# Four small reorderings in a fused scan, feed-forward and normalisation kernel: a weight loaded earlier, a wait dropped, a row sum and an Abs moved

## The chip, the cores and the metric

The kernel runs on one NeuronCore of a Trainium2 chip. The metric is device time in microseconds (us) of one execution, the median of several. Five engines work beside each other and meet only at semaphores: TensorE (PE, with its weight loads as PEld), VectorE (DVE), ScalarE (ACT), GpSimd (POOL) and SyncE (SP), which here only issues transfers (DMA). An engine works through its own instructions in the order in which the program has them; an instruction that waits holds back everything behind it on its engine.

## The reference, cut to what matters

`x` is 32 sequences of 512 steps with 256 features, in float32. A gated input goes through a linear scan, is added to `x` and normalised; then comes a feed-forward part whose activations and weights are rounded to a 4-bit grid in blocks of 16, again added and normalised.

```
u   = gelu(x @ W_u.T + b_u) * sigmoid(x @ W_g.T + b_g)
uB  = u @ Bm
s_t = s_{t-1} @ A.T + uB_t ;  y_t = s_t @ Cm.T + D
x1  = layernorm(x + y)
xq  = fp4(x1)                              # blocks of 16, grid 0 .5 1 1.5 2 3 4 6
h   = silu(xq @ fp4(w_gate).T) * (xq @ fp4(w_up).T)
out = layernorm(x1 + fp4(h) @ fp4(w_down).T)
```

## The kernel before, in words

The time axis is cut into 16 chunks of 32 steps per sequence, which gives 512 columns (sequence and chunk) that are scanned beside each other; the chunks' carries are put in later. Matmuls are done in a split form: each operand is kept as a high part (`..._hi`, the rounded value) and a low part (`..._lo`, what is left), and three products are summed (high by high, high by low, low by high).

There are three blocks, one after the other, and in each the order on every engine is written out by hand.

`scan_block` goes over 16 pairs of steps. SP issues, in order, the loads of the five weights, of the input steps and of the feed-forward weights, all on one queue. `weight(i, w)` is one transfer of 256 KB; `load_squares(j, ...)` brings input step j in four transfers of 128 KB whose contiguous pieces are 64 numbers long. On PE `turn_weight` transposes a weight; ACT keeps its high part, DVE its low part. For the first input step DVE works in this order: low part of `W_u`, low part of `W_g`, then `x_turn`, which transposes input step 0 (a wait for its four transfers), then the low half of that; ACT takes the high part in `first_split`. Then PE's `project(0)` begins with the matmuls `bank<-x_hi,wu_hi`, and before it PE has transposed `W_u`, `W_g` and `Bm`. `project(j)` waits for the low part of step j (`x_lo_ready`) and is twelve matmuls for each half. In `body(1, ...)` PE also had a wait on `w_kept`, ACT's copies of the first input product (`keep_w`), ahead of `project(3)`.

`carry_block` combines the chunks and turns the feed-forward weights.

`tile_block` goes over 128 tiles of 128 rows, software-pipelined: in one iteration (the middle tile `mid`) `new` is four tiles ahead, `quant` three, `nxt` one ahead, `prev` one behind, `old` two, `late` three and `done` four. For one tile: PE projects the states (`project`), DVE adds the row and sums it (`add_row`, which also releases `r1_ready`), ACT squares it, POOL makes mean and factor (`norm_ready`), ACT normalises; then come scaling, rounding, transposing (`x_q`, `xT_hi`, `xT_lo`), the two inner products (`inner_product`), Silu on ACT, the product h on DVE, and h's own rounding: DVE scales (`h_scaled`), ACT takes its magnitude (`h_mag`, an Abs written into `h_q`), DVE rounds twice (the lines of `round_up` and `round_back`), POOL scales back (`h_q_ready`), PE transposes h into two banks (`turned_b`, `turned_a`), ACT keeps the high parts (`hT_hi`, two instructions), PE subtracts them (`minus_ident`), ACT keeps the low parts (`hT_lo`, two instructions), and PE does the down product (`wdT_hi`, `wdT_lo`, `wd_tail`). In the first iterations there is one buffer for h, so Silu of the next tile waits for `h_grid_ready`. A tile in the prologue or the epilogue has `fixed` set, so its rules can differ from those of the loop. With the tiles counted from 0, `quant` is no longer live from the iteration with middle tile 125 on; of these iterations the four with middle tiles 125 to 128 still have a `prev`, and the ones behind them only finish.

## Time and profile before

| what | value |
|---|---|
| median of 3 runs | 1510.93 us (1510.59 to 1512.22) |
| the profiled execution's own time | 1508.18 us |
| its span, first to last instruction | 1506.4 us |
| PE busy | 1465.8 us (97%) |
| DVE busy | 1255.4 us (83%) |
| ACT busy | 925.5 us (61%) |
| POOL busy | 688.7 us (46%) |
| mean granted TensorE clock | 0.996 |

The span is shorter than the execution's own time by 1.8 us, which lies before the first and behind the last instruction. A matmul's end is modelled, so that matmuls which follow each other overlap in the rows; the distance between their starts is what one costs. Where a row ends in brackets, the engine stood idle for so many us before it, and the name is what the profile holds to have ended that. A wait on several semaphores is put down to one of them only.

### The profile page before, as it was taken

How to read it: one execution, taken by the hardware profiler on the slowest of the kernel's cores; microseconds unless marked ns; L12 is line 12 of the kernel's file. 1: busy time of each engine (PE TensorE's matmuls, PEld its weight loads, DVE VectorE, ACT ScalarE, POOL GpSimd, SP SyncE). 2: the span in 40 equal slices, each digit the busy share in tenths (PEclk: the TensorE clock that was granted, in tenths of full speed). 3: DMA queues.
4: the chain of work that ended last, by engine and by line, in shares of the span. 5: the costliest groups of instructions: out<-in, count | busy, mean ns of one | idle time of the engine just before them, and what ended most of it. 6: DMA issues, size and time to landing. Idle time of an engine off the chain costs nothing.

```text
span 1506.4 us, 29279 instructions
## 1 busy us (share of the span) xinstructions
PE 1465.8 (97%) x8498; PEld 1287.0 (85%) x8498; DVE 1255.4 (83%) x2819; ACT 925.5 (61%) x2099; POOL 688.7 (46%) x1178
## 2 busy tenths in 40 slices
PE   7999999999979999999999999999999999999997
PEld 5787888888868999889898988989898898989986
DVE  4676788886469999999989999998999999999985
ACT  4333443443447676777767676777767677777765
POOL 0101010111046656556665656566565656656564
PEclk9999999999999999999999999999999999999999
DMA  7222233233000000000000000000000000000000
GB/s 166 57 59 66 56 76 78 56 81 74 15 11 12 29 25 22 29 22 24 21 28 24 21 28 21 24 21 28 21 24 27 22 24 21 28 21 24 29 22 26
DMA packets 108081, 55.09 MB, mean 37 GB/s; under 512 B 71680, under 2 KB 107776, under 8 KB 108032
## 3 DMA queue, kind: packets, MB, share of 16 engines
q1 hardware_dynamic: 107344, 54.35, 13.9%
q8 instruction: 25, 0.41, 0.1%
q10 hardware_dynamic: 688, 0.13, 0.1%
q14 instruction: 24, 0.20, 0.0%
HBM read 37.69 MB, written 16.78 MB: 36 GB/s over the span
## 4 chain that ended last, share of the span: by engine, by line
DVE 30%; POOL 17%; issue 15%; ACT 8%; PE 1%; POOLq 0%; DVEq 0%; ACTq 0%; DMA 0%
DVE h_q L159 7%; POOL h_q L1308 6%; POOL x_grid L1314 5%; DVE xT_lo L1619 3%; DVE x_tok L1641 3%; POOL h_q L1304 3%; DVE x_tok L144 2%; DVE x_grid L144 2%; POOL x_tok L1329 2%; ACT bank L1577 2%; DVE x_tok L1688 2%; DVE x_first L1615 2%; DVE x_tok L1645 2%; ACT r_even L1527 2%; DVE x_tok L1653 1%
## 5 line engine op out<-in xcount | busy, mean ns | idle before, releaser
L1353 PE MATMUL bank<-guT_hi,xT_hi 128*128 128x512 f32 (+1 forms) x768 | 298.6, 389 | 0.0
L1353 PE MATMUL bank<-guT_hi,xT_lo 128*128 128x512 f32 (+1 forms) x768 | 287.5, 374 | 0.0
L1353 PE MATMUL bank<-guT_lo,xT_hi 128*128 128x512 f32 (+1 forms) x768 | 286.3, 373 | 0.0
L1304 POOL TENSOR_TENSOR h_q<-h_q,x_tok 128x64 f32<-128x64 f32 x128 | 37.7, 294 | 368.4 <-DVE h_q L159 368.4
L364 POOL TENSOR_TENSOR r_even<-r_even,Dbc 128x1024 f32 (+1 forms) x16 | 41.3, 2580 | 335.2 <-DMA r_even<-in_L_attn_x_dram 335.2
L1308 POOL TENSOR_TENSOR h_q<-h_q,x_tok 128x704 f32<-128x704 f32 x128 | 178.5, 1395 | 10.0
L1468 PE MATMUL bank<-wdT_hi,hT_hi 128*128 128x256 f32 x640 | 180.8, 283 | 2.2 <-ACT hT_lo L1550 2.0
L1468 PE MATMUL bank<-wdT_hi,hT_lo 128*128 128x256 f32 x640 | 181.0, 283 | 0.0
L1468 PE MATMUL bank<-wdT_lo,hT_hi 128*128 128x256 f32 x640 | 180.8, 283 | 0.0
L1353 PEld LDWEIGHTS bank<-guT_lo,xT_hi 128*128 128x128 f32 x768 | 144.8, 189 | 21.9
L1353 PEld LDWEIGHTS bank<-guT_hi,xT_lo 128*128 128x128 f32 x768 | 144.1, 188 | 21.8
L1353 PEld LDWEIGHTS bank<-guT_hi,xT_hi 128*128 128x128 f32 x768 | 144.7, 188 | 18.1
L556 ACT ACTIVATE u<-bank,bias_u 128x512 f32<-128x512 f32 x64 | 44.2, 690 | 176.7 <-PE bank L381 170.7
L1491 ACT ACTIVATE squares<-r_even,x_tok 128x256 bf16 (+1 forms) x248 | 128.3, 517 | 25.8 <-ACT squares L1491 12.3
L1521 ACT ACTIVATE hT_hi<-bank 128x256 fp32r<-128x256 f32 x128 | 49.4, 386 | 133.5 <-POOL x_tok L1331 130.2
L1550 ACT ACTIVATE hT_lo<-bank 128x256 fp32r<-128x256 f32 (+1 forms) x256 | 111.6, 491 | 27.7 <-PE bank L1448 27.7
L1345 PE MATMUL bank<-ident,h_q 128*128 128x128 f32 x768 | 126.3, 274 | 1.5 <-POOL h_q L1308 1.2
L1468 PEld LDWEIGHTS bank<-wdT_hi,hT_hi 128*128 128x128 f32 x640 | 121.5, 190 | 3.5 <-ACT hT_lo L1550 3.4
L1577 ACT ACTIVATE bank<-x_grid 128x256 f32<-128x256 f32 x128 | 49.7, 388 | 118.3 <-POOL x_grid L1314 118.2
L1468 PEld LDWEIGHTS bank<-wdT_hi,hT_lo 128*128 128x128 f32 x640 | 122.2, 191 | 0.0
L1468 PEld LDWEIGHTS bank<-wdT_lo,hT_hi 128*128 128x128 f32 x640 | 121.8, 190 | 0.0
L1296 POOL TENSOR_TENSOR x_q<-x_q,x_tok 128x256 f32<-128x256 f32 x128 | 100.7, 786 | 5.5 <-DVE x_q L1683 2.5
(243 smaller groups left out, 4327.9 us busy)
## 6 DMA issues: line engine op xcount, KB each, us to landing
out_dram<-r_even SPq DMA_DIRECT2D x124, 128.0 KB, 1.7
x_tok<-in_L_attn_x_dram SPq DMA_DIRECT2D x116, 128.0 KB, 3.1
r_even<-in_L_attn_x_dram SPq DMA_DIRECT2D x16, 512.0 KB, 4.3
r_even<-in_L_attn_x_dram SPq DMA_DIRECT2D x60, 128.0 KB, 2.1
w_pair<-in_L_attn_x_dram SPq DMA_DIRECT2D x12, 128.0 KB, 5.2
w_all<-in_L_ffn_w_gate_dram SPq DMA_DIRECT2D x1, 640.0 KB, 5.6
w_all<-in_L_ffn_w_up_dram SPq DMA_DIRECT2D x1, 640.0 KB, 6.2
x_first<-in_L_attn_x_dram SPq DMA_DIRECT2D x4, 128.0 KB, 2.2
```

The costliest lines, as they stand in the source:

```text
L144: dve.scalar_tensor_tensor(grid, mag, STEP_MIN, grid, ALU.max, ALU.add).then_inc(ready, 1)
L159: dve.scalar_tensor_tensor(mag, mag, STEP_MIN, grid, ALU.max, ALU.subtract, reverse1=True).then_inc(ready, 1)
L1296: pool.tensor_tensor(blocks16(x_q[:, rescaled.parity, :]), blocks16(x_q[:, rescaled.parity, :]), spread(x_unit[:, rescaled.parity, :], P, ...
L1304: pool.tensor_tensor(blocks16(h_q[:, INNER:KCH * P]), blocks16(h_mag[:, INNER - KLAST:INNER]), spread(h_unit[:, prev.parity, (INNER - KLAS ...
L1308: pool.tensor_tensor(blocks16(h_mag), blocks16(h_mag), spread(h_unit[:, prev.parity, :], P, INNER), ALU.mult).then_inc(h_q_ready, 1)
L1314: pool.tensor_tensor(blocks16(x_grid), blocks16(row(quant)), spread(x_inv, P, DIM), ALU.mult).then_inc(x_scaled, 1)
L1345: return pe.matmul(out, block, ident[:, :], start=first, stop=last, is_transpose=True)
L1353: mm = pe.matmul(flat[:, a:b], x[:, kh, :], w[:, kh, a:b], start=i == 0, stop=i == len(todo) - 1)
L1468: pe.matmul(bank[:, FFN, 0:DIM], a[:, c, :], w[:, c, :], start=c == 0 and i == 0, stop=False)
L1491: act.activation(squares[:, :], x, ACT.Square, bias=sums[:, now, which:which + 1], scale=-float(DIM), accum_out=var[:, now, which:which + ...
L1550: act.activation(part, bank[:, b, 0:part.shape[1]], ACT.Copy).then_inc(hT_lo_ready, 1)
L1577: act.activation(x_mag, x_grid, ACT.Abs, scale=ROUND).then_inc(x_mag_ready, 1)
```

## The change

Four edits. `W_g` is issued ahead of the four transfers of input step 0 instead of behind them. The wait of PE on `w_kept` in the first body is gone. In the iteration whose middle tile is 1, `add_row` (for the tile four ahead) stands right behind the scaling of the first h, ahead of the work on the row to be quantised and of the first h's rounding, instead of behind it. And in the iterations in which no row is left to be quantised, ACT takes the magnitude of h ahead of the larger `hT_hi` copy instead of behind it, and waits for `norm_ready` only ahead of the final normalisation instead of at the iteration's start.

```diff
             weight(U_RAW, W_u)
+            weight(G_RAW, W_g)
             load_squares(0, 0, squares(0), first_loaded)
-            weight(G_RAW, W_g)
...
                 if not isinstance(i, int) or i > 1:
                     add_a2(i - 1)
-                else:
-                    pe.wait_ge(w_kept, 2)
...
-                if quant.live or done.live:
+                if quant.live:
                     act.wait_ge(norm_ready, norms)
+
+                def magnitude():
+                    act.wait_ge(h_scaled, prev.n + 1)
+
+                    need(act, turned_a, prev.n)
+                    act.activation(h_mag, h_of(prev), ACT.Abs, scale=ROUND).then_inc(h_mag_ready, 1)
...
+                if prev.live and not quant.live:
+                    magnitude()
                 if old.live:
                     act.wait_ge(turned_a, old.n + 1)
                     act.activation(hT_hi[:, 0:4, :], bank[:, HT_A, :].rearrange("p (c t) -> p c t", t=P),
                                    ACT.Copy).then_inc(hT_hi_ready, 1)
-                if prev.live:
-                    act.wait_ge(h_scaled, prev.n + 1)
-
-                    need(act, turned_a, prev.n)
-                    act.activation(h_mag, h_of(prev), ACT.Abs, scale=ROUND).then_inc(h_mag_ready, 1)
+                if prev.live and quant.live:
+                    magnitude()
                 if done.live:
+                    if not quant.live:
+                        act.wait_ge(norm_ready, norms)
...
-                if new.live and not mid.live:
+                ahead = not mid.live or (mid.fixed and mid.n == 1)
+                if new.live and ahead:
                     add_row()
...
                 if new.live:
-                    if mid.live:
+                    if not ahead:
                         add_row()
```

SP's queue at the very start, before: `r_even<-in_L_attn_W_g_dram` is `W_g`, and the first `w_pair` row is the four transfers of input step 0.

```order
L297 DMA r_even<-in_L_attn_W_u_dram 128x2x256
L309 DMA w_pair<-in_L_attn_x_dram 32x16x64 x4
L297 DMA r_even<-in_L_attn_W_g_dram 128x2x256
L297 DMA r_even<-in_L_attn_Bm_dram 128x2x256
L309 DMA w_pair<-in_L_attn_x_dram 32x16x64 x4
```

The same rows now:

```order
L297 DMA r_even<-in_L_attn_W_u_dram 128x2x256
L297 DMA r_even<-in_L_attn_W_g_dram 128x2x256
L309 DMA w_pair<-in_L_attn_x_dram 32x16x64 x4
L297 DMA r_even<-in_L_attn_Bm_dram 128x2x256
L309 DMA w_pair<-in_L_attn_x_dram 32x16x64 x4
```

Only `W_g` has moved, past the four transfers; everything behind keeps its place.

DVE in the iteration whose middle tile is 1, before: the row with `r_even,x_tok<-bank,r_even` is `add_row`; `x_tok<-x_tok 128x704` scales the first h, and the two rows with `h_q` are its rounding.

```order
L1615 SCALAR_TENSOR_TENSOR x_tok<-x_tok 128x704
L1619 TENSOR_TENSOR xT_lo<-bank,xT_hi 128x256
L1641 TENSOR_REDUCE x_tok<-x_first 128x16
L1645 TENSOR_SCALAR x_tok<-x_tok 128x16
L154 TENSOR_SCALAR x_tok<-x_tok 128x16
L144 SCALAR_TENSOR_TENSOR x_tok<-h_q,x_tok 128x704
L1653 RECIPROCAL x_tok<-x_tok 128x16
L159 SCALAR_TENSOR_TENSOR h_q<-h_q,x_tok 128x704
L1629 SCALAR_TENSOR_TENSOR r_even,x_tok<-bank,r_even 128x256
L1663 TENSOR_TENSOR w_pair<-bank,w_pair 128x256
```

The same rows now:

```order
L1620 SCALAR_TENSOR_TENSOR x_tok<-x_tok 128x704
L1634 SCALAR_TENSOR_TENSOR r_even,x_tok<-bank,r_even 128x256
L1624 TENSOR_TENSOR xT_lo<-bank,xT_hi 128x256
L1647 TENSOR_REDUCE x_tok<-x_first 128x16
L1651 TENSOR_SCALAR x_tok<-x_tok 128x16
L154 TENSOR_SCALAR x_tok<-x_tok 128x16
L144 SCALAR_TENSOR_TENSOR x_tok<-h_q,x_tok 128x704
L1659 RECIPROCAL x_tok<-x_tok 128x16
L159 SCALAR_TENSOR_TENSOR h_q<-h_q,x_tok 128x704
L1669 TENSOR_TENSOR w_pair<-bank,w_pair 128x256
```

The row sum has moved up past seven instructions, all those of the first h's rounding among them; the others keep their order.

ACT in the first of the last four iterations that take a magnitude, before: `hT_hi<-bank 128x512` is the larger high copy, `h_q<-x_first` the magnitude, `r_even<-r_even,x_tok` the final normalisation.

```order
L1521 ACTIVATE hT_hi<-bank 128x256
L1505 ACTIVATE xT_hi<-bank 128x256
L1535 ACTIVATE hT_hi<-bank 128x512
L1541 ACTIVATE h_q<-x_first 128x704
L1544 ACTIVATE r_even<-r_even,x_tok 128x256
L1550 ACTIVATE hT_lo<-bank 128x256
L1550 ACTIVATE hT_lo<-bank 128x512
```

The same rows now:

```order
L1525 ACTIVATE hT_hi<-bank 128x256
L1503 ACTIVATE xT_hi<-bank 128x256
L1520 ACTIVATE h_q<-x_first 128x704
L1541 ACTIVATE hT_hi<-bank 128x512
L1549 ACTIVATE r_even<-r_even,x_tok 128x256
L1555 ACTIVATE hT_lo<-bank 128x256
L1555 ACTIVATE hT_lo<-bank 128x512
```

Two instructions have changed places. The wait for `norm_ready`, which isn't a row of its own, stood ahead of the first of these rows and now stands ahead of the fifth.

## Rows read from the trace of the kernel before

**Rows 1.** The page: the chain that ended last, share of the span by engine.

```profile
DVE 30%; POOL 17%; issue 15%; ACT 8%; PE 1%; POOLq 0%; DVEq 0%; ACTq 0%; DMA 0%
```

**Rows 2.** Timeline of SP's issues at the start: start us, us, what.

```profile
1.26 2.04 SPq L309 DMA_DIRECT2D w_pair<-in_L_attn_x_dram  x4
2.81 0.49 SPq L309 DMA_DIRECT2D w_pair<-in_L_attn_x_dram  x1
3.35 0.49 SPq L297 DMA_DIRECT2D r_even<-in_L_attn_W_g_dram  x1
```

**Rows 3.** DMA issues between 3.3 and 3.6: KB, us from issue to landing.

```profile
r_even<-in_L_attn_W_g_dram SPq DMA_DIRECT2D x1, 256.0 KB, 5.9
w_pair<-in_L_attn_x_dram SPq DMA_DIRECT2D x1, 128.0 KB, 5.8
```

**Rows 4.** Timeline of the start, four engines: start, us, what, [idle before].

```profile
9.26 2.21 PE L396 MATMUL bank<-ident,r_even 128*128 128x128 f32 x8 [4.04 <-DMA r_even<-in_L_attn_W_g_dram]
...
11.05 0.69 DVE L635 SCALAR_TENSOR_TENSOR wg_lo<-bank,wg_hi 128x512 fp32r<-128x512 f32 x1 [4.47 <-ACT wg_hi L533]
...
11.66 1.25 DVE L652 STREAM_TRANSPOSE bank<-w_pair 128x1024 f32<-128x1024 f32 x1
...
12.95 1.08 ACT L545 ACTIVATE x_hi<-bank 128x512 fp32r<-128x512 f32 x2 [0.32 <-DVE bank L652]
...
14.32 0.79 PE L381 MATMUL bank<-x_hi,wu_hi 128*128 128x512 f32 x1 [2.85 <-DVE x_lo L663]
```

**Rows 5.** Stretches: PE, PEld, DVE, ACT, POOL busy (instructions), granted clock, DMA.

```profile
14.40:18.30 3.90, 3.90 (x9) 3.05 (x10) 2.77 (x3) 1.51 (x2) 2.08 (x1) 1.00 1.31 206
18.70:24.00 5.30, 5.30 (x28) 4.40 (x27) 2.69 (x4) 3.10 (x6) 0.00 (x0) 1.00 1.12 241
...
1493.30:1495.20 1.90, 1.90 (x11) 1.90 (x10) 0.00 (x0) 0.00 (x0) 1.82 (x4) 0.50 0.00 0
```

**Rows 6.** Timeline around the dropped wait: ACT's copy, DVE's low part, PE.

```profile
50.64 0.60 ACT L569 ACTIVATE w_pair<-bank 128x512 f32<-128x512 f32 x1
50.79 1.23 DVE L657 TENSOR_TENSOR x_lo<-bank,x_hi 128x1024 fp32r<-128x1024 f32 x1 [0.89 <-ACT x_hi L540]
...
52.12 0.48 PE L381 MATMUL bank<-x_hi,wu_hi 128*128 128x512 f32 x1 [1.51 <-ACT w_pair L569]
```

**Rows 7.** Timeline of the iteration whose middle tile is 1.

```profile
446.65 0.79 ACT L1541 ACTIVATE h_q<-x_tok 128x704 f32<-128x704 f32 x1 [2.13 <-DVE x_tok L1615]
...
447.48 0.89 DVE L144 SCALAR_TENSOR_TENSOR x_tok<-h_q,x_tok 128x704 f32<-128x704 f32 x1
...
449.21 0.42 DVE L1629 SCALAR_TENSOR_TENSOR r_even<-bank,r_even 128x256 f32<-128x256 f32 x1
...
449.75 1.40 POOL L1308 TENSOR_TENSOR h_q<-h_q,x_tok 128x704 f32<-128x704 f32 x1
449.78 0.47 PE L1371 MATMUL bank<-CC_hi,S_hi 128*128 128x512 f32 x1 [2.47 <-DVE r_even L1629]
...
451.23 0.40 PE L1345 MATMUL bank<-ident,h_q 128*128 128x128 f32 x2
```

**Rows 8.** Timeline of three of the last iterations, ACT and PE.

```profile
1467.37 0.61 ACT L1535 ACTIVATE hT_hi<-bank 128x512 fp32r<-128x512 f32 x1
...
1468.41 0.79 ACT L1541 ACTIVATE h_q<-x_first 128x704 f32<-128x704 f32 x1 [0.44 <-DVE x_first L1615]
1468.86 0.59 PE L1448 MATMUL bank<-hT_hi,minus_ident 128*128 128x256 f32 x2
...
1479.96 0.28 PE L1471 MATMUL bank<-wd_tail,hT_lo 128*128 128x256 f32 x1
...
1480.38 0.64 PEld L1345 LDWEIGHTS bank<-ident,h_q 128*128 128x128 f32 x6 [0.34 <-POOL h_q L1308]
...
1489.39 0.38 ACT L1521 ACTIVATE hT_hi<-bank 128x256 fp32r<-128x256 f32 x1 [3.22 <-POOL x_tok L1331]
...
1492.24 0.39 PE L1468 MATMUL bank<-wdT_hi,hT_hi 128*128 128x256 f32 x1 [1.31 <-ACT hT_lo L1550]
```

## The prediction, made before the changed kernel was run

> **What bounds the kernel now.** I read the chain that ended last first [rows 1]: DVE, POOL and ACT carry it with waits for issue between, PE almost nothing, though PE is busy nearly all the span. So the tiles are a loop in which the vector engines hand one tile's rounding on and PE fills the time. A step saved at one place is worth something only if it is on that handing-on, or if PE stands behind it. All four edits touch the two ends of the program or the seam between its blocks; the steady loop is left as it is, and what is gained or lost at an end is kept to the last instruction, since everything behind waits on semaphores and not on a clock time. I then read three pieces of the timeline: the first 20 us, the first h (446 to 452), and the last iterations (1465 to 1495).
>
> **W_g ahead of input step 0.** Before, SP issued the four transfers of step 0 first and `W_g` behind them [rows 2]. The last of the four landed at 2.81 + 5.8 = 8.61, `W_g` at 3.35 + 5.9 = 9.25 [rows 3]. PE took up `W_g` at 9.26; its high part, its low part on DVE (11.05) and only then the transposition of step 0 (11.66) follow in DVE's order, though step 0 had lain there since 8.61 [rows 4]. From the transposition to the first matmul of `project(0)` it is 14.32 - 11.66 = 2.66 us. Now `W_g` is the earlier one. From its arrival to the transposition took 11.66 - 9.26 = 2.40, so if it lands before 6.9 it holds nothing up, and being the second transfer of the queue, with 256 KB behind an equal `W_u`, it should be there by about 5. What is late next is step 0: its last transfer is now the last of the same bytes, so I take the moment at which `W_g` landed, 9.25. The transposition then starts at 9.3 instead of 11.66, a gain of 2.36 us. `Bm`, which PE must turn before `project(0)`, was part of the eight transposing matmuls that ended at 9.26 + 2.21 = 11.47 [rows 4]; `project(0)` would begin at 9.3 + 2.66 = 11.96, so it fits, with 0.5 to spare. ACT waited for the transposition (0.32 of idle time in [rows 4]) and moves with it. The transfers behind keep their place in the queue.
>
> Two things can change this term. Step 0 may land earlier (8.61 is the bound: 3.0 us gained) or later; if it lands only when DVE had begun before, 11.66, the gain is nothing. And the first matmuls run at half pace: 9 start in the 3.9 us of 14.40 to 18.30, against 28 in 5.3 us behind that [rows 5], 0.43 against 0.19 us each. The granted-clock column reads 1.00 in both, but a stretch that it does show at 0.50 (11 smaller matmuls in 1.9 us, at 1493) has this kind of pace, so I take the start to be at the lower level, 1.2 GHz. Before, the pace rose about 4.0 us after `project(0)` had begun. If it rises at the same distance again, the whole 2.36 stays. If it rises at the same moment as before, 18.3, PE does 6.4 us of slow matmuls (15) where it did 4.0 (9.4): it has gained 5.5 matmuls, each worth about 0.22 at the later pace (8 of the 28 are the smaller transposing ones), which is 1.2 us. If it rises a us sooner, about 0.4 more is gained. I take 2.36, since nothing in the rows ties the rise to a moment of the program, with 0 to 3.0 as the ends and 1.2 as the pace's own.
>
> On this the Trainium skill has a rule (TensorE: Matmul & The Clock Gate, Part 1, on the clock gate): the array starts throttled, activity releases it, and the moment of release shifts from run to run because the gate's own counting doesn't begin with the kernel. That speaks for a head that is not the same length in each run, and the ends above are what it would be worth; no row here shows it.
>
> **The wait on `w_kept`.** The profile puts 1.51 us of PE's idle time to it, but it had long been satisfied: ACT's copy ended at 50.64 + 0.60 = 51.24, DVE's low part of step 3, for which the same matmul also waits, at 50.79 + 1.23 = 52.02, and PE started at 52.12 [rows 6]. So `x_lo_ready` stands in the same place and the edit is worth 0, at the most the 0.10 between the two.
>
> **The row sum ahead of the first h.** PE stood idle 2.47 us, from 447.31 to 449.78, for exactly this sum [rows 7]. With the sum moved up to about 446.6, PE runs its projection at once, 447.3 to 448.8 (451.23 - 449.78 = 1.45 long). But the next thing in PE's order is the transposition of the first h, and POOL ended that at 449.75 + 1.40 = 451.15, with PE starting on it at 451.23: no time lies between. So the idle time moves behind the projection and does not go, unless h comes sooner, and it comes later: the sum now stands ahead of the rounding of h on DVE. ACT's magnitude was there at 446.65 + 0.79 = 447.44, and DVE began to round at 447.48; DVE was not waiting there, so what is put ahead of it delays it. The sum lasts 0.42 [rows 7]; a little of that overlaps, and I take 0.4 lost. Behind it stand POOL's scaling, and the normalisation and quantisation of the next rows that queue behind it on POOL, so I see nothing that would hide it. The ends: 0 (if DVE did have slack here that the rows hide) to 0.45.
>
> **The last iterations.** Only the order on ACT changes. In three of them ACT stood idle 3.22 us for `norm_ready`, one is shown in [rows 8], with the smaller `hT_hi` copy, the larger one and the magnitude queued behind it. Now the small copy goes out as soon as PE has transposed, the magnitude as soon as DVE has scaled, and only the final normalisation waits. That makes h's rounding about 1 us earlier in two of them. But PE is what these iterations wait for next: its down product's last matmul started at 1479.96 and the next transposition at 1480.38, with 0.34 of idle time between on the weight loads [rows 8], so about 0.3 us per iteration is all there is. Against that stands the first of the four: there the magnitude waited for DVE (0.44 idle) and the larger copy had been done before it, at 1467.37 to 1467.98, in time for PE's subtraction at 1468.86. Now the copy follows the magnitude, which starts at 1468.41 as before; it starts at about 1469.1 and ends at 1469.7, and PE stands 0.9 us. With the 0.3 of room that PE has in this iteration and the two behind it, 0.3 to 0.5 is left over at first, and it is gone again two iterations later. Then the last down product, which waited for the low parts behind magnitude and normalisation (1.31 idle at 1492.24), has one copy less ahead of it on ACT: 0.3 us gained. Sum 0.3 gained; the ends are 0.5 lost (the stall stays) and 1.3 gained (the stretch at 0.50 at 1493 no longer occurs, where 1.9 us of matmuls would take half).
>
> **Sum.** 2.36 + 0 - 0.4 + 0.3 = 2.3 us gained on the profiled execution's own 1508.18, which was 2.75 under the median of the runs. Put against the median: 1510.93 - 2.3 = 1508.6 us.
>
> **Rivals.**
> *More at both ends.* The pace at the start rises early or step 0 lands at 8.61 (3.0), and the slow stretch at 1493 goes (1.3 with the 0.3 in it): 3.0 + 1.3 - 0.4 = 3.9, so 1507.0. For it: both are matters of a clock that the rows show changing without any change of work. Against: the idle times of PE ahead of 1493 remain much as they were. The row sum would belong here too if PE's 2.47 were a bound after all (then up to 2 more); the 0.08 between POOL's end and PE's start speaks against that.
> *The head gives half.* The pace rises at the same moment as before, or step 0 lands a us later than I take it, because its transfers now run beside `Bm`'s: 1.2 + 0.3 - 0.4 = 1.1, so 1509.8. The Trainium skill says that on one issuing queue completion isn't first-in first-out (DMA: Bandwidth & Descriptors, Queues, rings and completion order); by that step 0 need not be done before `Bm`. In the rows the transfer issued later, `W_g`, did land later, by 0.64.
> *The first tiles lose more.* PE's idle time there becomes one piece of about 2.9 us (448.8 to 451.6). Ahead of 1492.24 PE had stood idle 1.31, and before that while ACT waited until 1489.39 [rows 8], and a stretch at 0.50 followed [rows 5]. The same here would make the next inner product slow: at half pace a stretch of 2 to 3.4 us costs 1 to 1.7. Then 2.3 - 1.4 = 0.9, so 1510.0. Against: behind the 2.47 of before there was none.
> *Slower.* The four transfers of step 0, in pieces of 64 numbers, are served so far behind `W_g` and beside `Bm` and step 1 that they land after 11.66. From there each us of delay is a us lost; at 13.2, say, it is 1.5 + 0.4 - 0.3 = 1.6 lost, so 1512.5. Against: all the bytes up to `W_g` had landed by 9.25 in the old order, and the new one adds none.
>
> **Chances.** My case 0.42, more at both ends 0.27, half a head 0.17, first tiles 0.09, slower 0.05. A measurement of this kernel tells about 0.2% from no change, 3.0 us: faster means under 1507.9, slower over 1513.95. The first rival and a little of my own case are under that, 0.33; slower by so much needs step 0 to land after 14.5, or two misfortunes together, 0.04; the rest, 0.63, is within. For the range I take in the first rival's 1507.0 with half a us for the runs' own spread, 1506.5, and above the third's 1510.0 with a us for the same, 1511.0.
>
> **What would show it.** Step 1: DVE's first transposition at about 9.3 and the first `x_hi,wu_hi` matmul at about 12.0; if they are at 10.5 or later, step 0's landing was what I had wrong. How many us of `project(0)` run at 0.43 each shows the clock's part. Step 2: PE's start on the second half of the first body is still 0.1 behind DVE's low part. Step 3: PE's projection ahead of the first h without a wait, and then a wait of some 2.9 us for POOL's `h_q`, with DVE's last rounding of h 0.4 later after its scaling than before. Step 4: a wait of about 0.9 on PE's `minus_ident` in the iteration of middle tile 125, none of 3.22 on ACT, and a start of the last down products earlier by 0.3 against the end of the loop. The prediction is wrong if the gain at the start is under 1.2, or if the seam's wait goes instead of moving.

## The result, and the profile after

| what | before | after |
|---|---|---|
| median of 20 executions each, taken in turns | 1507.31 us (1503.92 to 1512.22) | 1503.79 us (1500.96 to 1508.61) |
| ratio after to before, 95% interval | | 0.9974 (0.9964 to 0.9983) |
| the profiled execution's own time | 1508.18 us | 1500.96 us |
| its span | 1506.4 us | 1499.2 us |
| PE busy | 1465.8 us (97%) | 1464.2 us (98%) |
| DVE, ACT, POOL busy | 1255.4, 925.5, 688.7 us | 1254.8, 925.3, 684.0 us |

0.9974 of 1507.31 is 3.9 us less, 2.6 to 5.4 by the interval. The direction was forecast, the time was not: 1503.79 lies outside 1506.5 to 1511.0. The three executions of before that stood ahead of the prediction (1510.59, 1510.93, 1512.22) are among the four slowest of the 20, and the traced execution of after is the fastest of its 20, so neither the old median nor the 7.2 us between the two spans is the size of the change.

The chain that ended last has hardly moved [rows 1]. Page of after, its share of the span by engine:

```profile
DVE 30%; POOL 16%; issue 15%; ACT 8%; PE 1%; POOLq 0%; DVEq 0%; ACTq 0%; DMA 0%
```

The start, timeline of PE and DVE of after (start, us, what, idle before and what ended it):

```profile
4.29 2.05 PE L396 MATMUL bank<-ident,r_even 128*128 128x128 f32 x8 [4.29 <-DMA r_even<-in_L_attn_W_u_dram]
...
8.62 1.26 DVE L650 STREAM_TRANSPOSE bank<-w_pair 128x1024 f32<-128x1024 f32 x1 [0.92 <-DMA w_pair<-in_L_attn_x_dram]
...
9.66 1.09 PE L396 MATMUL bank<-ident,r_even 128*128 128x128 f32 x4 [3.32 <-DMA r_even<-in_L_attn_Bm_dram]
11.29 0.80 PE L381 MATMUL bank<-x_hi,wu_hi 128*128 128x512 f32 x1 [0.54 <-DVE x_lo L661]
...
17.00 0.46 PE L381 MATMUL bank<-x_lo,wu_hi 128*128 128x512 f32 x1
17.30 0.39 PE L381 MATMUL bank<-x_hi,wu_lo 128*128 128x512 f32 x1
```

`W_g` is now turned in one piece with `W_u`. DVE waits for step 0 alone, and that landed at 8.62, as early as before [rows 3], although `W_g` was ahead of it. `project(0)` begins at 11.29 instead of 14.32 [rows 4]. The first matmuls stand 0.43 apart again, but up to 17.0, that is for 5.7 us. By the same measure (up to the first matmul that the next one follows within 0.33) it was 4.4 before, from 14.32 to 18.70, and not the 4.0 that the prediction read from [rows 5].

The place of the dropped wait, timeline of DVE and PE of after:

```profile
48.40 1.23 DVE L655 TENSOR_TENSOR x_lo<-bank,x_hi 128x1024 fp32r<-128x1024 f32 x1 [0.88 <-ACT x_hi L538]
...
49.68 0.50 PE L381 MATMUL bank<-x_hi,wu_hi 128*128 128x512 f32 x1 [1.47 <-DVE x_lo L655]
```

PE still stands there, 1.47 instead of 1.51 [rows 6], and the profile now names DVE's low part, which ended at 48.40 + 1.23 = 49.63. This start of PE, 52.12 before and 49.68 now, is the mark "step 3" in what follows.

The iteration whose middle tile is 1, timeline of after:

```profile
439.82 1.08 DVE L1620 SCALAR_TENSOR_TENSOR x_tok<-x_tok 128x704 f32<-128x704 f32 x1
440.83 0.41 DVE L1634 SCALAR_TENSOR_TENSOR r_even<-bank,r_even 128x256 f32<-128x256 f32 x1
...
441.46 0.41 PE L1369 MATMUL bank<-CC_hi,S_hi 128*128 128x512 f32 x1
...
443.06 0.85 DVE L159 SCALAR_TENSOR_TENSOR h_q<-h_q,x_tok 128x704 f32<-128x704 f32 x1
...
444.36 1.39 POOL L1306 TENSOR_TENSOR h_q<-h_q,x_tok 128x704 f32<-128x704 f32 x1
...
445.80 0.44 PE L1343 MATMUL bank<-ident,h_q 128*128 128x128 f32 x2 [2.76 <-POOL h_q L1306]
```

PE's projection runs without a wait at 441.46, and the idle time of 2.47 [rows 7] has become one of 2.76 behind it.

The last iterations, timeline of ACT and PE of after, and then the granted clock in one stretch of the last two (columns as in [rows 5]):

```profile
1461.66 0.79 ACT L1520 ACTIVATE h_q<-x_first 128x704 f32<-128x704 f32 x1 [1.82 <-DVE x_first L1620]
1462.36 0.58 ACT L1541 ACTIVATE hT_hi<-bank 128x512 fp32r<-128x512 f32 x1
1462.99 0.61 PE L1446 MATMUL bank<-hT_hi,minus_ident 128*128 128x256 f32 x2 [0.83 <-ACT hT_hi L1541]
...
1483.91 0.61 PE L1446 MATMUL bank<-hT_hi,minus_ident 128*128 128x256 f32 x2 [2.54 <-ACT hT_hi L1541]
1485.26 0.58 PE L1466 MATMUL bank<-wdT_hi,hT_hi 128*128 128x256 f32 x1 [0.73 <-ACT hT_lo L1555]
```

```profile
1485.00:1488.30 3.30, 3.04 (x14) 3.04 (x15) 0.22 (x1) 0.69 (x3) 2.71 (x6) 0.50 0.14 45
```

The magnitude goes out ahead of the larger copy, and PE stands 0.83 for that copy. ACT's 3.22 waits [rows 8] are gone, but in the last iteration but one PE stands 2.54 and 0.73 where before it stood 1.90 and 1.31, and the down product behind it runs at 0.50, as before. That down product starts at 1485.26, and at 1492.24 before. Measured from DVE's last rounding in middle tile 124's iteration (first row: before, second: after) that is 29.68 instead of 29.92, 0.24 earlier:

```profile
1462.32 0.84 DVE L159 SCALAR_TENSOR_TENSOR h_q<-h_q,x_tok 128x704 f32<-128x704 f32 x1
```

```profile
1455.58 0.85 DVE L159 SCALAR_TENSOR_TENSOR h_q<-h_q,x_tok 128x704 f32<-128x704 f32 x1
```

To find the change in the 7.2 us, I set marks on both traces. Gained at step 3: 2.44. At POOL's last addition in the scan (375.20 and 371.46): 3.74; the 1.3 between the two come mostly from one wait of PE, which after's trace doesn't have (timeline of PE of before):

```profile
121.33 0.50 PE L381 MATMUL bank<-x_hi,wu_hi 128*128 128x512 f32 x1 [1.57 <-DVE r_even L704]
```

This row of before is one of two such waits in its scan; the rows of `x` are added there, and POOL's addition had waited for their transfer. At the first h's last rounding the gain is 5.39, at that of middle tile 124's iteration 6.74, at the end 7.2. What is the change in this, and what only these two executions, is what the experiments had to tell.

### The profile page after: what moved, and what is told of

Same layout as the page of the kernel before. It is cut to its first block, busy times and chain, and to the rows that moved or that the text cites. A ratio compares the mean times of both kernels' runs of the same rounds, so it can differ in the third digit from the quotient of the medians.

```text
span 1499.2 us, 29279 instructions
## 1 busy us (share of the span) xinstructions
PE 1464.2 (98%) x8498; PEld 1287.4 (86%) x8498; DVE 1254.8 (84%) x2819; ACT 925.3 (62%) x2099; POOL 684.0 (46%) x1178
## 4 chain that ended last, share of the span: by engine, by line
DVE 30%; POOL 16%; issue 15%; ACT 8%; PE 1%; POOLq 0%; DVEq 0%; ACTq 0%; DMA 0%
DVE h_q L159 7%; POOL h_q L1306 5%; POOL x_grid L1312 5%; DVE xT_lo L1624 3%; DVE x_tok L1647 3%; POOL h_q L1302 2%; DVE x_tok L144 2%; DVE x_grid L144 2%; POOL x_tok L1327 2%; ACT bank L1582 2%; DVE x_tok L1694 2%; DVE x_first L1620 2%; DVE x_tok L1651 2%; ACT r_even L1531 2%; DVE x_tok L1659 1%
## 5 line engine op out<-in xcount | busy, mean ns | idle before, releaser
L554 ACT ACTIVATE u<-bank,bias_u 128x512 f32<-128x512 f32 x64 | 44.1, 689 | 175.5 <-PE bank L381 169.4
```

## The experiments

Sixteen kernels ran, each timed in turns with the kernel before on one chip, in groups of four per chip. The table has the traces; "step 3" is the mark above, "waits" counts PE's waits of over 1 us in the scan of the kind just shown, "rounding" is from DVE's scaling of the first h to its last rounding (lines 1615 and 159 of before), "last five" from middle tile 124's last rounding to 128's, "end" from there to the end of the span.

| kernel | project(0) | step 3 | waits | rounding | last five | end | time to before's, 95% |
|---|---|---|---|---|---|---|---|
| before | 14.32 | 52.12 | 2 | 2.91 | 29.58 | 14.50 | |
| before_again | 14.77 | 52.51 | 2 | 2.91 | 29.64 | 14.35 | 1.0008 (0.9997 to 1.0019) |
| row_only | 14.79 | 51.89 | 2 | 3.24 | 29.61 | 14.47 | 0.9997 (0.9986 to 1.0007) |
| tail_only | 14.90 | 52.19 | 2 | 2.91 | 28.77 | 16.24 | 0.9998 (0.9988 to 1.0008) |
| tail_busy_only | 14.91 | 52.62 | 2 | 2.90 | 29.62 | 13.81 | 0.9995 (0.9985 to 1.0006) |
| after | 11.29 | 49.68 | 1 | 3.24 | 28.75 | 14.87 | 0.9974 (0.9964 to 0.9983) |
| after_again | 11.18 | 48.77 | 1 | 3.24 | 28.77 | 14.88 | 0.9987 (0.9977 to 0.9997) |
| head_only | 11.02 | 48.86 | 2 | 2.91 | 29.59 | 14.50 | 0.9971 (0.9958 to 0.9983) |
| after_no_row | 11.42 | 49.42 | 2 | 2.91 | 28.77 | 15.89 | 0.9972 (0.9961 to 0.9983) |
| tail_late | 11.19 | 48.38 | 2 | 3.25 | 28.49 | 16.08 | 0.9969 (0.9957 to 0.9981) |
| tail_busy | 11.22 | 49.51 | 2 | 3.24 | 28.76 | 13.48 | 0.9971 (0.9959 to 0.9984) |
| best | 10.98 | 48.40 | 2 | 2.90 | 28.77 | 13.50 | 0.9973 (0.9960 to 0.9986) |
| wg_on_act | 10.57 | 47.52 | 2 | 3.25 | 28.75 | 15.01 | 0.9969 (0.9957 to 0.9980) |
| lean | 11.93 | 49.98 | 1 | 2.91 | 29.56 | 14.47 | 0.9994 (0.9983 to 1.0006) |
| bm_first | 12.50 | 49.69 | 2 | 3.25 | 28.78 | 15.98 | 1.0013 (0.9999 to 1.0027) |
| busy_both | 11.25 | 48.59 | 3 | 3.24 | 28.75 | 15.88 | 0.9982 (0.9967 to 0.9997) |
| busy_gap2 | 11.42 | 48.76 | 1 | 3.24 | 28.75 | 15.11 | 0.9989 (0.9979 to 0.9999) |
| busy_full | 11.12 | 47.06 | 3 | 3.24 | 28.75 | 13.55 | 0.9983 (0.9969 to 0.9997) |

**The parts alone.** First the head.

```diff
             weight(U_RAW, W_u)
+            weight(G_RAW, W_g)
             load_squares(0, 0, squares(0), first_loaded)
-            weight(G_RAW, W_g)
```

> W_g ahead of input step 0, and nothing else of the change. Theory (the parts add: head 2.4, row sum -0.3, last iterations +0.5, the rest of the 7.2 us between the two profiles is the executions' own spread): 2.4 us faster than before; first x_hi,wu_hi matmul at about 11.3, the slow pace of project(0) until about 17, the matmul that began at 52.12 before now at about 49.7; from there the distances are those of before, a wait of PE near 121 for the rows' landing may come or not. Rival 1 (the row sum gives the gain that the head and the tail don't explain): 2.4 or less here. Rival 2 (the new order of the transfers also shortens the scan, by the 1.6 us at 121 and what follows): 3.9 here, with 49.7 at the first mark and about 2.4 + 1.6 gained at the start of the tiles in every execution.

Timeline of the start of head_only, DVE and PE:

```profile
8.34 1.26 DVE L652 STREAM_TRANSPOSE bank<-w_pair 128x1024 f32<-128x1024 f32 x1 [0.66 <-DMA w_pair<-in_L_attn_x_dram]
...
11.02 0.79 PE L381 MATMUL bank<-x_hi,wu_hi 128*128 128x512 f32 x1 [0.71 <-DVE x_lo L663]
```

Step 3 came at 48.86, and the two scan waits are both there. Its time is 0.9971 of before's: this one edit gives as much as the whole change. But 4.4 us (2.6 to 6.3) is again more than the trace's 3.3 at step 3, so rival 2 is not out by this run; the two scan waits and a loop of before's length speak against it.

The row sum alone, as in the change (`ahead = not mid.live or (mid.fixed and mid.n == 1)` in place of `not mid.live`):

> The row sum ahead of the first h, and nothing else of the change. Theory: 0.3 us slower than before, which the times can't tell from nothing; from DVE's scaling of the first h (line 1615 of before) to its last rounding (line 159) it takes 3.2 instead of 2.91, and PE's wait of 2.47 on the row sum becomes one of about 3 on h behind the projection. Rival 1: over 1 us faster, with PE's projection ahead of the first h buying time for the inner products behind it, so that the second and third tiles' h come earlier against the first scaling. Rival 2: as the theory.

Timeline of row_only, DVE's scaling and last rounding, and PE:

```profile
444.32 1.08 DVE L1615 SCALAR_TENSOR_TENSOR x_tok<-x_tok 128x704 f32<-128x704 f32 x1
...
447.56 0.85 DVE L159 SCALAR_TENSOR_TENSOR h_q<-h_q,x_tok 128x704 f32<-128x704 f32 x1
...
450.30 0.44 PE L1345 MATMUL bank<-ident,h_q 128*128 128x128 f32 x2 [2.79 <-POOL h_q L1308]
```

3.24 instead of 2.91, and a wait of 2.79 behind the projection: 0.33 lost, and as much in each of the ten traces with this edit. Rival 1 is out, by the times too (0.9997).

ACT's order alone, the two ACT parts of the change's diff:

> Only ACT's order in the last four iterations with a magnitude (magnitude ahead of the larger hT_hi copy, wait for norm_ready late). Theory: 0.5 us faster; the distance from DVE's last rounding (line 159) of the middle tile 124's iteration, the first of the five last ones, to the end of the span falls from 44.08 to about 43.6; PE stands 0.83 on minus_ident in the iteration of middle tile 125 and not at all for ACT in the two behind it. Rival (prediction's own sum): 0.3, so 43.8. If the slow-clock stretch at the last down products comes and goes between executions, the last mark moves by up to 1.3 with it.

Stretches of tail_only from the last rounding on (columns as before):

```profile
1484.00:1489.40 5.40, 2.83 (x24) 2.59 (x23) 4.16 (x8) 2.62 (x7) 2.43 (x5) 0.99 0.01 3
1489.60:1496.20 6.60, 5.91 (x25) 5.01 (x24) 1.35 (x4) 1.93 (x6) 2.71 (x6) 0.51 0.07 22
```

Ahead of the last rounding it gains 29.58 - 28.77 = 0.81, in every trace with the edit; behind it the low clock lasts twice as long as in before, and that part takes 1.7 longer. The theory's 0.5 was read from one execution, after's, in which the stretch was the short one. PE's 0.84 on `minus_ident` came as expected.

The change without the row sum's move:

```diff
-                ahead = not mid.live or (mid.fixed and mid.n == 1)
+                ahead = not mid.live
```

> The changed kernel with the row sum put back behind the first h's rounding: W_g first, no wait on w_kept, ACT's new order at the end. Theory: 2.4 + 0 + 0.5 = 2.9 us faster than before, 0.3 better than the whole change. Rival 1 (the row sum is a gain): 2.5 or less, and worse than the whole change's 3.5 (1507.31 to 1503.79). Rival 2 (the transfers' order shortens the scan too): 4.2 or more.

0.9972, 4.2 us; it agrees with the whole change and with the head alone and can't be told from either. Step 3 is 49.42 without the wait on `w_kept`, 48.86 with it in head_only: the wait buys nothing that a trace shows.

**What sets the head: the pace.** To see whether PE's idle time makes the slow first matmuls, I gave it transpositions of the identity to do, into a bank that `project(0)` overwrites.

```diff
+            keep_busy(9)
             turn_weight(U_RAW, SB)
             turn_weight(G_RAW, SB + 1)
+            keep_busy(11)
```

> The changed kernel with PE kept busy at the start: 9 transpositions of the identity into a bank that project(0) overwrites, ahead of W_u's, and 11 more behind W_g's (20 added matmuls of 128x128, each some 0.26 us at the pace of W_u's and W_g's eight). Theory A (the pace of the first matmuls follows what PE did before, so the time that the slow pace costs is the part of the head that I mis-sized): the pace rises before project(0) begins, its matmuls stand 0.24 apart from the first on instead of 0.43, some 13 of them gain 0.2 each, 2.5 us, and the first matmul behind the low part of step 3 starts at about 46.9, where the three profiles with W_g first have 49.68, 48.86 and 49.42; 6 us faster than before in all. Theory B (the rise comes at a moment that has nothing to do with PE's work): slow until 15 to 17 as without the added matmuls, mark at 49.3, 4 us faster than before. Theory C (the pace rises early but ACT and DVE are next): some 1 us of the 2.5 arrives.

> As the kernel with 20 added matmuls, but with the 11 behind W_g's alone, so that PE is idle until W_u lands and from then on nearly without a gap to project(0). Theory A: the rise comes earlier than 15 to 17 by the 3 us of idle time that are filled, at 11 to 14, and the mark (matmul behind the low part of step 3) comes at 47.5 to 48.5. Theory B: rise at 15 to 17, mark at 49.3. Theory C: rise early, mark at 48.5 to 49.

 (that kernel has `keep_busy(0)` in the first place)

Timeline of PE in busy_both, the idle times ahead of `project(0)`, and its stretches from 6 us on:

```profile
9.39 0.63 PE L396 MATMUL bank<-ident,r_even 128*128 128x128 f32 x4 [0.92 <-DMA r_even<-in_L_attn_Bm_dram]
11.25 0.55 PE L381 MATMUL bank<-x_hi,wu_hi 128*128 128x512 f32 x1 [1.22 <-DVE x_lo L667]
```

```profile
6.00:7.90 1.90, 1.90 (x11) 1.90 (x10) 1.38 (x2) 1.54 (x3) 0.00 (x0) 1.00 1.24 222
8.10:11.30 3.20, 1.06 (x8) 0.60 (x6) 2.05 (x3) 1.52 (x4) 0.00 (x0) 1.00 1.30 225
11.50:14.70 3.20, 3.20 (x9) 2.46 (x9) 1.55 (x2) 1.04 (x2) 0.00 (x0) 0.51 1.14 313
```

The pace rose at 8.2; then PE stood idle 0.92 for `Bm` and 1.22 for step 0, and behind that the granted clock was 0.51, the lower of its two levels, 1.2 GHz, just when `project(0)` began. busy_gap2 did the same (up at 8.4, down at 11.8). So the rise is not at a fixed moment (theory B falls), but what is won can be lost again ahead of the place where it counts. In the third kernel the gaps are filled too:

```diff
-            keep_busy(11)
+            keep_busy(16)
             pe.wait_ge(weight_hi, 1)
             pe.wait_ge(weight_lo, 1)
             turn_weight(B_RAW, SB)
+            keep_busy(8)
             project(0)
```

> As the kernel with 9 and 11 added matmuls at the start, but 9, 16 and, behind Bm's transposition, 8, so that PE has hardly a gap from 1.6 to project(0). In the kernel with 9 and 11 the pace rose at 8.0, and fell again at 11.4 for 3.4 us, behind two idle times of 0.92 and 1.22. Theory (idle time ahead of project(0) brings the clock down again): no fall, project(0) at about 11.3 with 0.24 between its matmuls from the first on; over seven profiles the matmul behind the low part of step 3 began 35.75 + 0.45 x (us of project(0) at the slow pace) behind project(0)'s first, so it is 47.0 here, 2 us earlier than with W_g first alone (49.68, 48.86, 49.42, 48.38). Rival (the fall comes whatever PE does there): slow from about 11.4 to 14.8, mark at 48.6 as with 9 and 11. Of the time: the kernels with added matmuls were 1.6 to 2.3 us faster than before, those with W_g first alone 3.6 to 4.3, although their mark was earlier, so I expect anything from 2 to 6 us faster than before; if it is 2 again, busy transpositions at the start cost later what they give.

Timeline of PE in busy_full, the first matmuls of `project(0)`, and one further down:

```profile
11.12 0.48 PE L381 MATMUL bank<-x_hi,wu_hi 128*128 128x512 f32 x1
11.44 0.40 PE L381 MATMUL bank<-x_lo,wu_hi 128*128 128x512 f32 x1
11.67 0.40 PE L381 MATMUL bank<-x_hi,wu_lo 128*128 128x512 f32 x1
...
64.44 0.49 PE L381 MATMUL bank<-x_hi,wu_hi 128*128 128x512 f32 x1 [1.54 <-DVE r_even L709]
```

No fall, 0.23 from one matmul to the next from the second on, and step 3 at 47.06 against a forecast of 47.0. So the slow pace of the first product costs what I said it would, and in these three traces, one of each kernel, it is slow where PE had stood idle ahead of it and not slow where it hadn't. But the time is only 0.9983, 2.6 us (0.5 to 4.7), for a step 3 that came 5.2 earlier than the old head's mean. One place where it goes is the last row shown: a third scan wait, at 64.4, which no kernel without added matmuls had there. The rows of `x` haven't landed yet when PE comes by so early. busy_both has a wait there as well (66.3, 1.85). In these two, busy_both and busy_full, the scan took 325.5 and 325.0 from step 3 to POOL's last addition, against 321.2 to 323.8 in the traces without added matmuls, wg_on_act's 324.9 aside: some 1.6 of busy_full's 5.2. With the row sum's 0.3 that leaves about 3.3, which the interval holds. busy_gap2 has no wait at 64 and takes 324.4. Its trace shows a slow stretch in the scan instead, behind its one scan wait (144.06, 1.76):

```profile
144.90:148.30 3.40, 3.40 (x10) 2.66 (x9) 1.77 (x4) 0.00 (x0) 0.00 (x0) 0.50 0.00 0
```

wg_on_act has such a stretch too, from 146.3 on, and after_again from 144.9 on.

**What sets the head: step 0's landing.** `W_g` on ACT's queue, so that step 0 is issued one place earlier:

```diff
-            weight(G_RAW, W_g)
...
+            act.dma_start(raw[G_RAW], W_g.rearrange("(h p) k -> p h k", p=P)).then_inc(weight_loaded[G_RAW], 16)
             with nc.allow_non_contiguous_dma(reason="a column of a small vector"):
```

> The changed kernel with W_g issued by ACT, ahead of ACT's three small loads, so that SP issues input step 0 one place earlier. Theory (step 0's landing follows its own issue, since it landed 5.8 behind its last issue before and 8.6 in both orders): the last piece of step 0 lands 0.5 earlier, at about 8.1, W_g by 5.5, and DVE's first transposition starts at about 8.1 instead of 8.62; project(0) 0.5 earlier unless Bm is late; 0.5 us faster than the changed kernel. Rival (the engines that carry the transfers are shared, so that the landing follows the bytes ahead of it, whichever queue they are on): step 0 lands at 8.6 again, no gain, and W_u lands later by some tenths.

And `Bm` ahead of step 0 as well, one place later:

```diff
             weight(G_RAW, W_g)
+            weight(B_RAW, Bm)
             load_squares(0, 0, squares(0), first_loaded)
-            weight(B_RAW, Bm)
```

> The changed kernel with Bm issued ahead of input step 0 too. Theory (step 0 lands some 5.2 behind its last issue, not at the moment of the same bytes): its issues come 0.5 later, its transposition starts at 9.1 to 9.2 instead of 8.62, project(0) at 11.8, and the mark behind the low part of step 3 0.5 later than the changed kernel's, 49.4 on the average; 3.4 us faster than before instead of 3.9. Rival (landing follows the bytes ahead of it, the prediction's rule): Bm's 256 KB take the 0.64 to 1.1 that W_g took behind step 0, and the transposition starts at 9.3 to 9.7.

The third has `W_g` on ACT's queue too and no wait on `w_kept`, but row sum and ACT's order as before:

> The kernel before with W_g issued by ACT and without the wait on w_kept; row sum and ACT's order at the end as before. Theory (the head is all that the change gives): project(0) at 10.6, the mark behind the low part of step 3 at 47.5 to 48 (before 52.1, changed kernel 48.4 to 49.7), the first h's rounding 2.9 behind its scaling, 44.1 from middle tile 124's last rounding to the end; 4.5 us faster than before, as the changed kernel or some tenths better. Rival (row sum and last iterations give 1 us of the measured 3.9 after all): 3.5 or less.

DVE's first transposition in wg_on_act, lean and bm_first, one row of each timeline:

```profile
7.89 1.26 DVE L650 STREAM_TRANSPOSE bank<-w_pair 128x1024 f32<-128x1024 f32 x1 [0.40 <-DMA w_pair<-in_L_attn_x_dram]
```

```profile
9.26 1.26 DVE L650 STREAM_TRANSPOSE bank<-w_pair 128x1024 f32<-128x1024 f32 x1 [1.92 <-DMA w_pair<-in_L_attn_x_dram]
```

```profile
9.83 1.26 DVE L650 STREAM_TRANSPOSE bank<-w_pair 128x1024 f32<-128x1024 f32 x1 [1.89 <-DMA w_pair<-in_L_attn_x_dram]
```

wg_on_act and lean have the same head and differ by 1.4 us, on two chips. So one trace says little about a landing that is issued this way; the seven with `W_g` first on SP's queue lie much closer, `project(0)` at 10.98 to 11.42. bm_first's 9.83 is 1.2 behind after's 8.62 where one issue place is 0.5: there the rival, the bytes ahead, is nearer, but with a landing that differs by 1.4 between two kernels of the same head one trace doesn't decide it. What I can't explain is bm_first's time. Its trace gains 2.6 at step 3 (against 52.27, the mean of the five with the old head) and 2.9 us of span, and that execution was the fastest of its ten, 1505.34; the median is 1507.11, against 1507.48 of before in that call. Whether the others had a much later step 0 or something else isn't to be seen from here. lean's 0.9994 is less than its trace promises, too (2.3 at step 3), though its interval, up to 2.6 us, holds that; both ran on a chip on which before itself took 1507.48, against 1508.50 and 1508.55 on the two used ahead of it.

**What sets the end.** The new order from the iteration of middle tile 126 on only:

```diff
+                swapped = not quant.live and quant.n > TILES
-                if prev.live and not quant.live:
+                if prev.live and swapped:
                     magnitude()
...
-                if prev.live and quant.live:
+                if prev.live and not swapped:
                     magnitude()
```

> The changed kernel, but ACT's new order of magnitude and larger hT_hi copy only from the iteration of middle tile 126 on; in that of 125 the copy stands first again (the late wait for norm_ready stays). Theory: PE's stall of 0.83 on minus_ident there goes; of it 0.3 arrive, as h_q is next; from DVE's last rounding of middle tile 124's iteration to that of 128's it takes 28.4 instead of 28.75 (before: 29.58). Rival (PE idle elsewhere takes all of it): 28.75. The end: behind the last rounding before took 14.5, the three profiles with ACT's new order 14.87, 15.89 and 16.24, with 3.4 or 6.8 us at the lower clock there; I expect one of these two kinds again, 14.9 or 16.0, the second if PE's idle time ahead of the last down products is what brings the clock down. If the first four us at the low clock come instead with every order, 14.5.

The 0.83 is gone from the trace, and 28.75 - 28.49 = 0.26 of it arrives, as expected; behind the last rounding it was the longer kind of end, 16.08. Then PE was kept busy in its last two iterations, with transpositions of the identity into a bank that nobody reads any more:

```diff
+                ending = old.live and not mid.live
+                if ending:
+                    keep_busy(18 if old.n < TILES - 1 else 4)
                 if old.live:
                     pe.wait_ge(hT_hi_ready, 2 * old.n + 2)
...
+                if ending:
+                    keep_busy(4)
                 if old.live:
                     pe.wait_ge(hT_lo_ready, 2 * old.n + 2)
```

> The changed kernel with PE kept busy in its last two iterations: 18 transpositions of the identity ahead of the wait for hT_hi in the first of them, 4 ahead of the wait for hT_lo, 4 and 4 in the second, into a bank that nobody reads any more. Theory (PE's idle times of 2.54 and 0.73 there bring the clock down, and the slow last down products are what ACT's new order loses at the end): no stretch at 0.50 behind the last rounding, and 13.0 to 13.5 from there to the end instead of 14.87 to 16.24. Rival (the clock falls for another reason): 14.9 or 16 as before, or longer by what the added matmuls hold up.

Timeline of PE in tail_busy, and two of its stretches:

```profile
1487.30 0.62 PE L1453 MATMUL bank<-hT_hi,minus_ident 128*128 128x256 f32 x2 [0.61 <-ACT hT_hi L1550]
...
1488.65 0.39 PE L1475 MATMUL bank<-wdT_hi,hT_hi 128*128 128x256 f32 x1 [0.29 <-ACT hT_lo L1564]
```

```profile
1470.00:1487.70 17.70, 17.09 (x115) 15.58 (x114) 13.63 (x26) 10.70 (x23) 6.11 (x14) 1.00 0.05 17
1487.70:1494.00 6.30, 5.46 (x41) 4.61 (x40) 1.32 (x3) 4.12 (x12) 2.73 (x6) 1.00 0.12 40
```

With the gaps filled the granted clock is 1.00 up to the last down product, and the end takes 13.48 instead of 14.87 to 16.24. One trace says that the filling isn't the only way there: busy_full, with nothing added at its end, has after's idle times, no slow stretch, and an end of 13.55. Timeline of PE in busy_full, and the stretch around it:

```profile
1485.53 0.61 PE L1453 MATMUL bank<-hT_hi,minus_ident 128*128 128x256 f32 x2 [2.55 <-ACT hT_hi L1548]
1486.88 0.39 PE L1473 MATMUL bank<-wdT_hi,hT_hi 128*128 128x256 f32 x1 [0.73 <-ACT hT_lo L1562]
```

```profile
1484.00:1490.00 6.00, 3.56 (x25) 3.00 (x25) 2.39 (x5) 3.63 (x9) 2.72 (x6) 1.00 0.08 25
```

So these idle times can go with a fall and need not: of the fifteen traces without filling at the end fourteen have the slow stretch, of the three with filling none. By time tail_busy, 0.9971, can't be told from the change's 0.9974. The same filling on the kernel before, and on the change without the row sum:

> The kernel before with the added transpositions in PE's last two iterations (18, 4, 4, 4) and nothing else. Theory (the clock falls because PE stands idle there): no stretch at 0.50 ahead of the last matmul, 13.1 to 13.5 from the last rounding to the end instead of 14.5, with 29.6 ahead of it as before: 1 to 1.4 us faster than before. Rival (the drop comes anyway or the added matmuls are in the way, since the waits here are 1.91 and 1.31 instead of 2.54 and 0.73, and 18 may be too many): 14.5 or more, no gain.

> The changed kernel without the row sum's move and with the added transpositions in the last two iterations. Theory (the parts add): head 3.0, row sum's 0.3 not lost, ACT's order 0.8 gained ahead of the last rounding and 1.0 gained behind it: 4.8 us faster than before, and better than the changed kernel on the same chip by 1.5 to 2. Rival (ACT's order is worth nothing with a busy PE): 4.0.

tail_busy_only: 13.81, so 0.7 gained where 1.0 to 1.4 was expected; the clock holds, but the last h is rounded no earlier than before (29.62), and in the last iteration PE waits 0.16 for it and 0.79 for its high parts. Its time is 0.9995, nothing that can be told. With the new order on ACT the same filling is worth more in the traces: from middle tile 124 to the end before takes 29.58 + 14.50 = 44.08, tail_busy_only 43.43, best 42.27. ACT's new order in the ten traces in which nothing was filled at the end (tail_late's among them) takes 42.30 to 45.01, mean 44.1.

**The same again.** The changed kernel and the kernel before once more, unchanged, on one chip:

> The changed kernel once more, unchanged, on the chip on which before is traced once more too. Theory (the head gives 3.0, the landing of step 0 scatters by some tenths, the rest is the executions' spread): step 0's transposition at 8.4 to 8.8, project(0) at 11.0 to 11.5, mark behind the low part of step 3 at 48.4 to 49.7, 3 us faster than before; at most one scan wait of 1.6 to 1.9 more or less than before's two. Rival (the head's size goes with the chip): the transposition over 9.0 or the mark over 50, and under 2 us faster.

> The kernel before, unchanged, timed against itself. Nothing else than 0, with an interval that shows what the comparison can tell: about 1 us to each side. Its trace: project(0) at 14.3 to 14.9, mark at 51.9 to 52.2, two scan waits, 14.5 from the last rounding to the end.

after_again is 0.9987 of before's time, 2.0 us (0.5 to 3.5) where the first comparison had 3.9 (2.6 to 5.4); before against itself came out at 1.0008 with an interval that just holds 1. So a difference of 2 us between two such comparisons can't be told from nothing. Step 3 of the two traces: 52.51 and 48.77. On this chip the medians are before 1507.84, after_again 1504.47, best 1502.26.

## Why the prediction was right or wrong

**The sum's base: wrong, and the largest part of the miss.** The step "Put against the median: 1510.93 - 2.3" took three executions for the level of a kernel whose executions span 8 us. Before's median over 20 was 1507.31 in the same comparison, and 1507.48 to 1508.55 in the others. That is 3.6 of the 4.8 us between 1508.6 and 1503.79. The sign was in the numbers: the profiled execution's 1508.18 lay 2.75 under that median, and I noted it and did no more with it. The range then gave the spread half a us below and one above.

**W_g ahead of step 0: right in kind, its term mis-sized, 3.3 instead of 2.36.** Two steps of it missed, in opposite directions. The landing was taken as "the moment at which `W_g` landed, 9.25"; it was 8.3 to 8.8, so `project(0)` began at 10.98 to 11.42 and not at 11.96. `W_g`, the last of these bytes before, had taken 5.9 us from issue to landing; step 0's last piece, the last of them after, took 5.3. And before's traced 14.32 was the earliest of five (14.32 to 14.91). Means of the five without and the seven with `W_g` first on SP's queue: 14.74 and 11.19, a gain of 3.55. The pace was to stay slow for the same 4.0 us; it was slow for 3.7 on the mean of the five and for 4.5 with `W_g` first. Over fifteen traces without added matmuls at the start step 3 comes 36.0 + 0.42 x (us of `project(0)` at the slow pace) behind its start, within 0.6, so that takes 0.3 back: 52.27 and 49.00, 3.27 gained. In the two first traces both errors met, and the 2.44 there looks like the forecast 2.36 by accident. The moment at which the pace rose lay between 14.4 and 17.0 in these seven, and in the two of the changed kernel itself at 17.0 (after) and 15.2 (after_again). Here the traces agree with the rule of the Trainium skill cited in the prediction (TensorE: Matmul & The Clock Gate, Part 1), that the moment shifts from run to run.

**The wait on w_kept: right.** PE starts 0.05 to 0.1 behind DVE's low part with and without it.

**The row sum: right.** 0.33 lost, forecast 0.4, and the wait moved behind the projection as 2.76, forecast 2.9. POOL's end is what PE stood for.

**The last iterations: the starts came as forecast, the clock's term was mis-sized.** The stall of 0.9 on `minus_ident` came (0.83). The down product at 1492.24, forecast 0.3 earlier, came 0.24 earlier in after (29.68 behind the rounding instead of 29.92) and in six more of the ten traces below; in the other three, where the slow stretch began ahead of it, it came at 30.0. The path was not quite the forecast one: PE stood 0.64 longer ahead of the subtraction, as the larger copy follows the magnitude there too, and 0.58 less ahead of the product. The step that failed is the term for the slow stretch: among the term's ends it stood as a gain, 1.3 at best, and never as a loss. In ten traces with the new order and no filling at the end it was as long as before in four, and these take 43.6 to 43.9 from middle tile 124's rounding to the end, mean 43.72, against 44.05 in the five with the old order: 0.3 gained, the forecast size. It was twice as long in five (44.6 to 45.0, 0.7 lost on the mean), and missing in busy_full (42.30). On the mean of the ten, 44.1: nothing. None of the five traces with the old order has the longer stretch; these counts suggest that the new order brings it about, and don't show it.

**The sum.** By the traces 3.3 + 0 - 0.3 + 0 = about 2.9 us. Both comparisons of the whole change hold this (2.6 to 5.4, and 0.5 to 3.5). The rest of the 7.2 between the first two traces are things that come and go in kernels of either kind: one scan wait more or less, the clock in the first tiles, and a loop, from the second h's last rounding to middle tile 124's, of 1003.9 or 1005.0 us (tail_busy_only, with the old head, has 1003.8; best, with the new one, 1004.9).

**The rivals.** "More at both ends" is the nearest by its number, 3.9 gained, but half of its mechanism: step 0 did land at 8.6, the slow stretch at the end did not go. "Half a head" needed a late step 0 or a pace that rises at the same moment as before; step 0 was never late in the order as changed, and the pace rose at 14.4 to 17.0 where the old head had 17.5 to 19.1. "Slower" needed a landing behind 11.66; the latest seen, bm_first's, is 9.83. "The first tiles lose more": the clock fell behind the first h in six of the ten traces with the row sum moved (after and row_only among them) and in three of the eight without (tail_only, lean, best). So the fall doesn't need the move, and whether the move makes it likelier isn't shown.

**Open.** Why bm_first loses by time what its trace gains, and whether the head's worth differs from chip to chip beyond the intervals.

## What to carry to other kernels

A weight that the first product needs should not be queued behind an input that is needed later than its preparation; ask of each transfer at the start how much work stands between its landing and the first product, and issue the longest first. An idle time of PE costs twice where a slow clock follows it: harmless matmuls into a dead bank went with an end that was 0.7 to 2.8 us shorter in the traces, which the times can't tell, and at the start with no gain in time over the change alone; two of the three traces have one more wait for a transfer behind it. For effects of 0.2%, take the level and its spread from many executions before writing a range, and read the size of a part from the distance between two marks in several traces, not from the spans of two.

## What the runs showed of the hardware that was not expected

The granted clock fell to 0.50 though PE had worked between its idle times: behind 0.92 and 1.22 at the start of busy_both, and behind 2.54 and 0.73 at the end of after; with 0.61 and 0.29 left in tail_busy it stayed at 1.00. It also stayed at 1.00 behind 2.55 and 0.73 in busy_full, so the same idle times can go with a fall in one execution and without one in another. The column also shows 1.00 for the first matmuls, which stand 0.43 apart as those at 0.50 do, so the pace at the start is read from the starts of the matmuls. And the same order of transfers brought step 0 in at 7.89 on one chip and 9.26 on another.
